# The shared network of a mixture of experts, run in the attention loop two pairs behind

### Which function is being tuned?

```python
d = irfft(rfft(x, axis=C) * wfilt)                    # along the 256 channels
x = x + gelu(conv_w @ d + conv_b)
t = to_tokens(x)                                       # (32, 196, 256)
t = t + attention(ln_t(t))                             # 16 heads of 16, q and k normed
xt = ln_t(t)                                           # 6272 tokens
scores = softmax(xt @ gate_w.T); topk_w, topk_idx = top_k(scores, 2)
out = 0
for e in range(8):
    we = sum(where(topk_idx == e, topk_w, 0))
    out += we[:, None] * ffn(xt, w1[e], b1[e], w2[e], b2[e])   # 256 -> 1024 -> 256, gelu
out += ffn(xt, sw1, sb1, sw2, sb2)                     # the shared network
return from_tokens(t + out)
```

### Which lines change?

The shared network of pair c = a - 2 moves into iteration a of the attention loop. Its input, two f16 halves still in SBUF (`XR`), is transposed in rounds 0 and 2 (`turns`); the eight slices of its first product run back to back in round 4, right after the convolution's stage and its gelu (`burst`); its second product runs in eight parts of 12 matmuls in rounds 6, 7, 8, 9, 11, 12, 13 and 15 (`results`). Biases and the residual are added from SBUF and `out` is stored from there, so `t2_d` is gone. Two `drain` passes after the last iteration finish the last two pairs. In the second block the 25 shared tiles are gone; the first routed tile waits for its own weights, whose loads now start with the block. To make room in SBUF and PSUM, the filter has one buffer, the exponentials three, some tiles share memory, and the product with V uses one PSUM bank, from which a copy (`OC`) is taken every four rounds; the projection starts with two of its four quarters. The score tiles stay in rounds 5 to 13.

```diff
-STAGE_AT = (1, 4, 6, 7, 9, 11, 13, 14)
+STAGE_AT = (1, 4, 5, 7, 9, 11, 13, 14)
+BURST = 4
+TILES_IN_BURST = {}
 TILES_AT = [()] * 5 + [(0,), (1, 2), (3,), (4, 5), (6, 7), (8, 9), (10, 11), (12, 13), (14, 15)] + [()] * 2
+RESULT_AT = {6: 0, 7: 1, 8: 2, 9: 3, 11: 4, 12: 5, 13: 6, 15: 7}
...
                 for r in range(STEPS):
                     rounds(r, j, u)
+                    if fused and r in (0, 2):
+                        turns(r // 2, c)
...
                     if ahead == 2 and r in STAGE_AT:
                         front(STAGE_AT.index(r), j + 1, u)
+                    if r == BURST:
+                        burst(c, fused, mid if ahead >= 1 else None)
+                        close()
+                    if fused and r in RESULT_AT:
+                        results(RESULT_AT[r], c)
                     for s in tiles[1:]:
                         tile(s, *mid)
...
-            for r in range(STEPS):
-                post(r, PAIRS - 1, False)
+            drain(PAIRS - 2)
+            drain(PAIRS - 1)
...
# TensorE
+            def slices(f, c):
...
+                    pe.wait_ge(hg_done, FT * c + f - 1)
+                for k in range(CT):
+                    at = slice(k * FF + f * P, k * FF + (f + 1) * P)
+                    for w, x in ((S1H, k), (S1H, CT + k), (S1L, k)):
+                        mm = nc.tensor.matmul(F[:, f % 2, 0:NT], w[:, at], XT[:, x, :],
+                                              start=(k == 0 and w is S1H and x == k), stop=(k == CT - 1 and w is S1L))
+                mm.then_inc(hs_done, 1)
+            def results(k, c):
+                g, part = divmod(k, 4)
+                t, rest = 2 * g + part // 2, part % 2
...
+                for f in range(4 * rest, 4 * rest + 4):
+                    for h, w in ((HH, S2H), (HH, S2L), (HL, S2H)):
+                        mm = nc.tensor.matmul(AV[0:TT, 1, t % 2 * C:(t % 2 + 1) * C], h[:, f, t * TT:(t + 1) * TT],
+                                              w[:, f * C:(f + 1) * C],
...
# ScalarE, VectorE, GpSimd, for each slice
+                nc.scalar.activation(H[f % 3][:], F[:, f % 2, 0:NT], ACT.Gelu, bias=SB1[:, f:f + 1],
+                                     scale=1.0 / WSCALE).then_inc(hg_done, 1)
+                nc.vector.tensor_copy(HH[:, f, :], H[f % 3][:]).then_inc(hhs_done, 1)
+                nc.gpsimd.tensor_tensor(HL[:, f, :], H[f % 3][:], HH[:, f, :], ALU.subtract).then_inc(hls_done, 1)
...
-                    act.wait_ge(pv_done, STEPS * a + max(s - 3, 0) + FIRST)
+                    act.wait_ge(pv_done, STEPS * a + max(s - 2, 0) + FIRST)
...
+                    nc.vector.tensor_copy(OC[k % 2][:].rearrange("p i n -> p (i n)"), AV[:, 0, 0:NT]).then_inc(o_copied, 1)
...
# experts
-            span(0)
-            with eng.Fori(1, NE // 2) as q:
-                span(q)
-            shared(SHARED - 1, SHARED // 2, 0)
             two(0)
             with eng.Fori(1, ROUTED // 2) as r:
                 two(r)
```

More of the change, by code:

```diff
@@ L106, in ring, with attention @@
     return slice(slot * size, (slot + 1) * size) if isinstance(slot, int) else bass.ds(slot * size, size)
-def attention(nc, keep, entry_d, ws_d, rows_t, t2_d, x, filt, cst, conv_wT, conv_b, wqkT, bqk, qk_sb, wv, bv, wp, bp,
-              gate_w, w1, w2, tab, token_row):
+def attention(nc, keep, entry_d, ws_d, rows_t, x, filt, cst, conv_wT, conv_b, wqkT, bqk, qk_sb, wv, bv, wp, bp,
+              gate_w, w1, b1, w2, b2, tab, token_row, out):
     ctx = ExitStack()
@@ L137, in attention @@
         T2 = sb("T2", [P, CT, NT])
+        S1H, S1L = sb("S1H", [P, WN], F16), sb("S1L", [P, WN], F16)
+        S2H, S2L = sb("S2H", [P, WN], F16), sb("S2L", [P, WN], F16)
+        SB1, SB2 = sb("SB1", [P, FT]), sb("SB2", [TT, C])
+        H = [sb(f"HS{i}", [P, NT]) for i in range(3)]
+        HH, HL = sb("HHS", [P, FT, NT], F16), sb("HLS", [P, FT, NT], F16)
+        YS = sb("YS", [TT, COMBOS, C])
         X = [sb(f"X{u}", [P, CT, NT]) for u in range(2)]
-        FL = [sb(f"FL{u}", [P, 3, NT]) for u in range(2)]
+        FL = sb("FL", [P, 3, NT])
         G = sb("G", [P, CT, NT])
-        GX = sb("GX", [P, CT, NT])
-        GE = sb("GE", [P, CT, NT])
         XC = sb("XC", [P, CT, NT])
-        SQ = sb("SQ", [P, CT, NT])
+        SQ = G
+        XT = XC[:].bitcast(F16).rearrange("p c (h n) -> p (c h) n", h=2)
         RS = sb("RS", [P, NT])
@@ L207, in attention @@
         centred, centred_out = sem("centred"), sem("centred_out")
-        x_in = [sem(f"x_in{u}") for u in range(2)]
+        x_in, fl_in = [sem(f"x_in{u}") for u in range(2)], sem("fl_in")
         split_out = [sem(f"split_out{u}") for u in range(2)]
@@ L231, in attention, with schedule, burst @@
         small_set, stats_ready = sem("small_set"), sem("stats_ready")
-        def schedule(eng, front, rounds, tile, centre, tail, post, shared_weights, half=lambda s, j, u: None):
+        def schedule(eng, front, rounds, tile, centre, tail, post, shared_weights, turns, slices, results,
+                     close=lambda: None, half=lambda s, j, u: None):
+            def burst(c, fused, mid):
+                for f in range(FT):
+                    if fused:
+                        slices(f, c)
+                    if mid and f in TILES_IN_BURST:
+                        tile(TILES_IN_BURST[f], *mid)
             def iteration(j, u, ahead=2):
                 mid = (j, 1) if u == 0 else (j + 1, 0)
+                c = 2 * j + u - 2
+                fused = not (isinstance(j, int) and 2 * j + u < 2)
                 for r in range(STEPS):
                     rounds(r, j, u)
+                    if fused and r in (0, 2):
+                        turns(r // 2, c)
                     if not (isinstance(j, int) and 2 * j + u == 0):
-                        post(r, 2 * j + u - 1, ahead == 2)
+                        post(r, c + 1, ahead == 2)
                     tiles = TILES_AT[r] if ahead >= 1 else ()
@@ L259, in iteration, with drain @@
                 tail(1, j, u)
+            def drain(c):
+                for r in range(STEPS):
+                    if r in (0, 2):
+                        turns(r // 2, c)
+                    if c == PAIRS - 2:
+                        post(r, PAIRS - 1, False)
+                    if r == BURST:
+                        burst(c, True, None)
+                        close()
+                    if r in RESULT_AT:
+                        results(RESULT_AT[r], c)
             for u in range(2):
@@ L271, in schedule @@
             iteration(0, 1)
-            with eng.Fori(1, PAIRS // 2 - 2) as j:
+            iteration(1, 0)
+            iteration(1, 1)
+            with eng.Fori(2, PAIRS // 2 - 2) as j:
                 iteration(j, 0)
@@ L319, in front @@
                     load(a + 1, 1 - u)
+                if s == 1 and not (isinstance(a, int) and a == PAIRS - 1):
+                    sp.wait_ge(filt_done, count(5 * a + 3))
+                    sp.dma_start(FL[:], filt[a + 1]).then_inc(fl_in, 16)
                 if s == 8:
@@ L413, in shared_weights @@
             def shared_weights(k):
-                h, l = ((keep.S1H, keep.S1L), (keep.S2H, keep.S2L))[k]
+                h, l = ((S1H, S1L), (S2H, S2L))[k]
                 pool.wait_ge(sw_hi, k + 1)
@@ L801, in tail @@
                         dve.wait_ge(logits, a)
-                    for m in range(CT):
+                    for m in (1, 0):
+                        dve.wait_ge(proj_done, 2 * a + 2 - m + FIRST)
                         nc.vector.scalar_tensor_tensor(out=T2[:, m, :], in0=AV[:, m, 0:NT], scalar=BP[:, m:m + 1],
@@ L805, in tail, with slices, results @@
                                                        op0=ALU.add, op1=ALU.add).then_inc(t2_done, 1)
-            schedule(dve, front, rounds, tile, lambda j, u: None, tail, post, shared_weights)
+            def slices(f, c):
+                dve.wait_ge(hg_done, FT * c + f + 1)
+                if f == 0:
+                    wait(dve, ys_done, 2 * c)
+                nc.vector.tensor_copy(HH[:, f, :], H[f % 3][:]).then_inc(hhs_done, 1)
+            def results(k, c):
+                if k in (3, 7):
+                    g = k // 4
+                    dve.wait_ge(ys_done, 2 * c + g + 1)
+                    dve.wait_ge(trb_done, c + 1)
+                    rows = YS[:, 2 * g:2 * g + 2, :].rearrange("p i c -> p (i c)")
+                    nc.vector.scalar_tensor_tensor(out=rows, in0=AV[0:TT, 1, :], scalar=1.0 / WSCALE, in1=rows,
+                                                   op0=ALU.mult, op1=ALU.add).then_inc(ys_evac, 1)
+            schedule(dve, front, rounds, tile, lambda j, u: None, tail, post, shared_weights, lambda i, c: None,
+                     slices, results)
         @block.tensor
@@ L877, in front @@
                 if s == 2:
+                    if not (isinstance(a, int) and a < 4):
+                        pe.wait_ge(hg_done, FT * (a - 3))
                     pe.wait_ge(t1_done, a + 1)
@@ L989, in experts @@
```

(157 more changed lines are left out.)

204 lines of the change are left out of this document (106 added, 98 removed).

### Where does the old version spend its time?

One profiled execution on the slowest core, in us unless ns is written; L12 is line 12 of the kernel. 1 busy time (PEld: TensorE's weight loads), 2 busy tenths in 40 slices (PEclk: granted clock), 3 DMA queues, 4 the chain that ended last, 5 costly groups with the idle time before them and its releaser, 6 DMA issues. The chain is left out here.

```text
span 2252.4 us, 45710 instructions
## 1 busy us (share of the span) xinstructions
PE 1820.2 (81%) x14320; PEld 1245.3 (55%) x14320; DVE 1248.8 (55%) x3143; ACT 919.8 (41%) x1583; POOL 709.9 (32%) x811
## 2 busy tenths in 40 slices
PE   4547767677777787777865739999999999999997
PEld 2223333333333333333332328888899999999997
DVE  1245554645565556555655435555576666666665
ACT  1215443534454435444443414444444444444443
POOL 1211132123212322232222230000056656655664
PEclk8669888888987888879786559999999999999999
DMA  3231433143314331433133223434322223232232
GB/s 104 72 61 40 106 85 65 64 100 89 70 57 100 89 74 53 103 87 87 44 85 84 58 88 111 146 107 144 107 46 47 47 48 50 48 49 47 47 49 42
DMA packets 145874, 169.01 MB, mean 75 GB/s; under 512 B 19776, under 2 KB 124946, under 8 KB 145424
## 3 DMA queue, kind: packets, MB, share of 16 engines
q1 hardware_dynamic: 120016, 138.28, 22.9%
q0 software_dynamic: 25792, 29.87, 8.3%
HBM read 103.79 MB, written 64.74 MB: 75 GB/s over the span
## 5 line engine op out<-in xcount | busy, mean ns | idle before, releaser
L604 ACT ACTIVATE PR<-SC 98x784 f32<-98x784 f32 x256 | 210.5, 822 | 348.7 <-PE SC L931 348.5
L1134 ACT ACTIVATE H<-hp,B1E 128x256 f32<-128x256 f32 x448 | 212.1, 473 | 340.7 <-PE hp L1332 338.2
L762 DVE TENSOR_REDUCE MX<-SC 98x4 f32<-98x784 f32 x256 | 249.4, 974 | 122.3 <-PE SC L931 122.0
L1332 PE MATMUL hp<-XT,W1H 128*128 128x256 f16 x1792 | 296.5, 273 | 0.0
L1200 DVE TENSOR_TENSOR HL<-H,HH 128x256 f16<-128x256 f32 x648 | 275.9, 426 | 22.4
L1342 PE MATMUL yp<-W2H,HL 128*128 x896 | 244.3, 273 | 0.0
L1342 PE MATMUL yp<-W2L,HH 128*128 x896 | 244.3, 273 | 0.0
L1332 PE MATMUL hp<-XT,W1L 128*128 128x256 f16 x896 | 244.3, 273 | 0.0
L1342 PE MATMUL yp<-W2H,HH 128*128 x896 | 244.3, 273 | 0.0
L1285 POOL DMA_INDIRECT out<-Y,DEST x112 | 188.7, 1685 | 39.0 <-POOL NOUGHT L1254 24.2
L931 PE MATMUL SC<-QS,KS 49*98 49x196 f16 x1024 | 105.2, 290 | 112.9 <-ACT PR L604 108.4
(11 more groups left out here) (174 smaller groups left out, 3443.9 us busy)
## 6 DMA issues: line engine op xcount, KB each, us to landing
WC<-in_w SPq DMA_DIRECT2D x64, 256.0 KB, 4.1
FL<-in_filt SPq DMA_DIRECT2D x16, 588.0 KB, 6.9
QS<-split_d SPq DMA_DIRECT2D x96, 98.0 KB, 4.4
KS<-split_d SPq DMA_DIRECT2D x96, 98.0 KB, 5.6
ws_d<-WCH_H SPq DMA_DIRECT2D x64, 128.0 KB
ws_d<-WCH_L SPq DMA_DIRECT2D x64, 128.0 KB
ROWS<-rows_t SPq DMA_DIRECT2D x25, 256.0 KB, 2.9
T<-t_d SPq DMA_DIRECT2D x25, 256.0 KB, 3.1
```

The lines of the kernel that those rows point to most:

```text
L604: nc.scalar.activation(PR[s % 4].rearrange("p h i n -> p h (i n)"), SC[0][0:TT, :, 0:NT], ACT.Exp, scale=HD ** -0.5).then_inc(ex_done, 1)
L762: nc.vector.tensor_reduce(MX[:, 0:2, 2 * pp:2 * pp + 2, combo], SC[1][0:TT, :, 0:NT].rearrange("p h (i n) -> p h i n", i=2), AX.X, ALU.max ...
L1134: nc.scalar.activation(H[f % 4][:], hp[f % 4][:, 0:SLOTS], ACT.Gelu, bias=bias[:, f:f + 1], scale=1.0 / WSCALE).then_inc(gelu_done, 1)
L1332: mm = nc.tensor.matmul(hp[f % 4][:, 0:SLOTS], w[:, at], XT[:, x, :], start=(k == 0 and w is w1h and x == k), stop=(k == CT - 1 and w is w1l))
```

### How fast was the old version?

| what | value |
|---|---|
| time, median of 3 runs | 2271.09 us (2268.94 to 2275.45) |
| profiled execution: its time | 2254.24 us |
| profiled execution: span | 2252.4 us |
| mean granted TensorE clock over the span | 0.883 |
| TensorE (PE) busy | 1820.2 us, 81% |
| VectorE (DVE) busy | 1248.8 us, 55% |
| ScalarE (ACT) busy | 919.8 us, 41% |
| GpSimd (POOL) busy | 709.9 us, 32% |

### What was expected?

TensorE in program order was taken to bound both blocks. Shared tiles -290, loop +150, drains +30 and cold start +12 summed to -98 us, so 2173, rounded to 2178 us; range 2110 to 2265 us.

### What happened to the run time?

Slower: a run takes 1.8% more time than it did.

The changed kernel takes 2311.59 us (median of 4 runs, 2309.04 to 2315.03) against 2270.48 us (4 runs) before: ratio 1.0178, 95% interval 1.0157 to 1.0199. It is 41 us slower, where a sum of 98 us less and a time of 2178 us were forecast. The profiled execution has a span of 2310.4 us and a mean granted clock of 0.892. The two profiled executions are 58 us apart (2310.4 and 2252.4 us), as the one before was 16 us quicker than its median, so differences read from the traces add up to 58 us and not to 41.

What follows compares the result with a forecast made beforehand.

Steps and rivals of the forecast that it cites:

- the overlap: Attention loop: the burst falls into the 4.4 us in which TensorE waits for ScalarE after the convolution.
- 150 were forecast: Attention loop: 10 to 11 us added in each of 14 iterations, 150 us in all.
- 20 us of work: Attention loop: each pair's products take 17.3 us at full clock, with turns and copies some 20 us.
- 10 to 11: Attention loop: us left for each of 14 iterations after what is hidden and saved by the clock.
- Some 4 us of the waits for maxima are filled: Attention loop: second-product parts between a round's two score tiles fill some 4 us of waits for VectorE's maximum.
- A burst that keeps TensorE busy should save 2 us by the clock: Attention loop: gaps have the clock at 0.50; keeping TensorE busy there saves 2 us or so.
- 290 us of shared tiles: Second block: the shared tiles leave TensorE no room, so removing them saves some 290 us.
- 30 us of drains: After the last iteration: two drains run almost bare, 30 us more than the last pair's end now.
- 12 us of start: Expert block: starts cold, with placing, gathering and the first expert's weights in a row, 12 us.
- its rival: Attention loop: nothing hidden, clock stays 0.83, 24 us per iteration, 336 in all, 2359 us; chance of slower 0.14.

### Why was the prediction wrong?

The step that failed is the overlap: the forecast that the burst of first products (the eight slices of the shared network's first layer, back to back) would fall into the 4.4 us in which TensorE waits for ScalarE after the convolution. It did not fill that wait, it stood behind it. The burst writes the PSUM banks that the convolution's gelu empties, and that gelu comes on ScalarE behind a weight halving (the conversion of f32 weights to their f16 high half) that is held by a DMA store (10.17 us in one iteration), an exponential and a table load of 1.28 us. The two waits of the kernel before in this place, 3.6 and 3.1 us in the mean, became one of 7.9 us with the burst after it. The forecast had rested on a row that named ScalarE's exponential as the releaser. What ScalarE itself was waiting for was not read, though it stood in the trace of the kernel before: the same halving, held for 9.14 us in that iteration.

- The main cause of the loss of 41 us is that on balance the added work filled none of TensorE's idle time: an iteration of the attention loop grew from 75.1 to 95.8 us, by 20.7 us, against 18.4 us for its products at full clock (48 matmuls at 0.50 / 3 = 0.166 us and 96 at 0.109 us, by the timeline). TensorE's idle time in an iteration went from 19.0 to 22.1 us, where the forecast had some 8 us of it filled. Two waits for in-order queues ate the cover: with the order of ScalarE's queue edited the changed kernel is 78 us faster, with the order of VectorE's 39 us.
- Up to the last projection the changed kernel had lost 286 us in the traces (1585.6 against 1299.4 us), where 150 were forecast; behind it, it won back 230 us, where 248 were forecast. So 136 us of the miss are the loop's. The forecast's own terms, 20 us of work less 4.4 us for the wait after the convolution, 4 us for the waits for maxima and 2 us for the clock, leave 9.6 us for an iteration and not 10 to 11, which is small beside this.
- The first of the two waits is the held halving ahead of the burst. With only that halving moved behind the burst, the changed kernel took 2223.3 us beside 2259.4 us of the kernel before, 78 us less than unedited. The same move in the kernel before gave 39 us. So this hold costs the change 39 us more than it cost before. A part of it is the clock: after a wait of 7.42 us the burst's first five half slices (three matmuls each) ran at the lower level, 0.98 against 0.50 us each, 2.4 us in that iteration; with the halving moved the mean burst went from 10.3 to 9.1 us.
- The second is new. The stage with the norm's mean went from round 6 to 5, so that TensorE had no product of this stage left to do while VectorE did the gate work of round 6 ahead of a score tile's maximum. TensorE waited 6.3 us in each iteration for it, where before it waited 0.6 us in the iteration read. With that work spread over three rounds the changed kernel took 2260.7 us beside 2259.4 us, 39 us less than unedited. The spread also kept VectorE's compare off a GpSimd operation (416 instead of 2242 ns), and how the 39 us divide between the order and this is open. With both edits it took 2180.3 us, 0.9639 of the kernel before.
- "Some 4 us of the waits for maxima are filled" was too much. The 17.9 us in two iterations, from which it was taken, are waits of weight loads; the matmuls themselves stood 7.0 us in the same stretch of the kernel before. With two thirds of the second products left out, an iteration fell by 4.2 us for 7.0 us of arithmetic, so some 2.5 to 3 us were hidden. And one large wait opened beside the small ones: all waits of matmuls for maxima went from 3.9 to 9.2 us in an iteration. The row with the 7.0 us (total us, times, longest us):

```profile
PE SC L931 <- DVE MX L762: 7.0, 12, 1.4
```

- "A burst that keeps TensorE busy should save 2 us by the clock" half held. Over the 12 full iterations the granted clock rose from 0.85 to 0.89, but it was 0.67 and 0.50 in the 10 us around the two holes.
- The forecast saving of 290 us of shared tiles, less 30 us of drains and 12 us of start, made 248 us; measured from the last projection to the first routed scatter it was 342.4 - 112.0 = 230 us. From the last projection to the second block it is 72.5 us against 38.3 us before, 34 us more where 30 were forecast; from there to the first network product 24.6 us against 6.9 us, 18 us more where 12 were forecast.
- The forecast would have been hopeful even with both waits treated: an iteration then costs 87.2 us against 72.1 us of the kernel before with its halving moved, 15.1 us more instead of 10 to 11, and the change is worth 0.9828 - 0.9639, some 43 us, not 98. Spreading the gate work is no gain for the kernel before: it took 2232.9 us with both edits, 2215.5 us with the halving alone.

The prediction had named the outcome as its rival: nothing hidden, 24 us for each iteration at a clock of 0.83, 2359 us. The kernel went most of that way in the loop (20.7 of 24 us) and half of it in the time. But the rival had exponentials and score tiles queue behind the burst, while the queue that cost most stood ahead of it.

Open: how much of the 6.3 us is the order of VectorE's work and how much the slow operations inside it. Two of them, 1.8 us more for the compare and 1.2 us more for the normalised rows, make 3.0 us in that iteration; no run kept the order and took only GpSimd's work away. Nor did a run move the stage back to round 6 alone, so that the new wait comes of this move is read from the two timelines and not tested by itself.

### What carries over to other kernels?

A wait of the bound engine is room for other work only if that work needs nothing that stands behind the same wait: follow the releaser one step further, to what held it, before counting the hole as cover. When work goes into an in-order loop, check on each partner engine what now stands between a buffer's last write and its reader. Two orders that look alike can differ by which of VectorE's operations meets a GpSimd operation: the spread of the gate work gained 39 us in one kernel, where it took the compare off GpSimd's subtraction, and lost 17 us in its sibling, where it put it beside it (what that meeting alone costs a kernel was not tested). Look for such a pair in the trace after every change of order.

### What did the runs show of the hardware?

- VectorE's compare of 98x256 elements takes 416 ns alone and 2242 ns in all 16 pairs of the changed kernel, where it starts while GpSimd's subtraction of 2.12 us runs (828.71 to 830.83 us; the compare goes from 828.87 to 831.11 us). It does not slow in proportion, it ends 0.28 us after GpSimd's. In the kernel before, with the halving moved and the gate work spread, it starts 0.23 us into the subtraction instead of 0.16 us and takes 2176 ns, and again ends 0.28 us after it. The Trainium skill says in "SBUF — State Buffer", section "SBUF: two separate sides", that a VectorE operation with two SBUF inputs and a GpSimd operation that reads SBUF share a port pair as an exclusive lock, and the later one blocks. By that rule, the trace agrees.
- A wait of TensorE can cost twice, by itself and by the clock after it. In the changed kernel, after waits of 4.0 to 10.8 us, all 12 bursts of the full iterations had three to six half slices at the lower level (0.98 us each instead of 0.50) and took 9.8 to 10.8 us. With the halving moved each wait was 2.3 us; 5 of 12 bursts then ran at the upper level throughout and took 8.1 us, and 7 did not and took 9.7 to 9.8 us. So the length of the last wait alone does not settle the level.
- The gather of routing entries at the start of the second block landed 8.9 us after its issue (7.0 us in the kernel before), with the load of the first experts' weights on the way at the same time (325 GB/s from 1650 to 1700 us), and TensorE waited 17.4 us for it:

```profile
PE hp L1440 <- DMA ENTRIES<-entry_d,IDX: 17.4, 1, 17.4
```

No run took the weight loads away, so that they delay the gather is not shown.
